# One gathered column per step made by matrix products in the last two edge passes of a four-layer graph network

### Which function is being tuned?

```python
# third layer: h is x @ W by heads, (N, 4, 32)
e = e_src[src] + e_dst[dst]
e = jnp.where(e >= 0, e, 0.2 * e)
e_max = jnp.maximum(jax.ops.segment_max(e, dst, N), 0.0)
exp_e = jnp.exp(e - e_max[dst])
alpha = exp_e / (jax.ops.segment_sum(exp_e, dst, N)[dst] + 1e-10)
out = jax.ops.segment_sum(alpha[..., None] * h[src], dst, N)
...
# fourth layer
msgs = edge_weight[:, None] * x[row]
agg = jax.ops.segment_sum(msgs, col, N)
h = (agg + x) @ W1.T + b1 + agg * x @ W2.T + b2
out = jax.nn.leaky_relu(h, negative_slope=0.2)
```

### What does the change do?

In P2 and P3, for steps 10 to 122 of 0 to 123, GpSimd fetches 12 of the 13 columns, and the thirteenth is made by TensorE. Its indices are transposed into PSUM as 2-byte codes; VectorE compares them with the codes of all 49 blocks of 128 nodes in seven instructions of 128 x 896 2-byte elements, which gives 49 one-hot matrices; TensorE multiplies these with a copy of the table in SBUF, split into three bf16 parts (3 x 132 columns in P2, 3 x 128 in P3), and accumulates 49 products into PSUM; VectorE adds the three parts with one reduction into the thirteenth column. The compares for step n+1 stand in step n: in P2 ahead of the wait for the exponentials, in P3 behind the product and ahead of the scan. The table is loaded and split by DMA, ScalarE and VectorE in the first eight steps of each pass. At the end of P3 a tile that the split table overwrote is loaded again from device memory.

```diff
+GB = 7
+NGB = 7
+CODE = 8192
+FROM_PE, UPTO_PE = 10, IT - 1
+COLS_PE = UPTO_PE - FROM_PE
...
-                return K * (IT // 2)
+                return K * (IT // 2) - sum(n % 2 == b for n in range(FROM_PE, UPTO_PE)) * (self.cols > 0)
...
+            q.cols = COLS_PE if q in (P2, P3) else 0
...
+            def pair(i, by_pool):
                 for b in range(2):
                     g_.wait_ge(*q.on(f"free{b}", i + 1))
                     if q is P1:
                         g_.wait_ge(q.own(f"next{b}"), i + 1)
                     g_.sem_inc(S("pool_go"), 1)
-                    for k in range(K):
+                    for k in range(by_pool[b]):
                         g_.indirect_dma_start(to[b][:, k, 0:wd_s], None, q.tabs, bass.IndirectOffsetOnAxis(ap=ix_s[b][:, k:k + 1], axis=0))\
                           .then_inc(q.rows(b, 0)[0], 16)
 
-            with g_.Fori(0, IT // 2) as i:
-                pair(i)
+            if not q.cols:
+                with g_.Fori(0, IT // 2) as i:
+                    pair(i, (K, K))
+                return
+            with g_.Fori(0, FROM_PE // 2) as i:
+                pair(i, (K, K))
+            with g_.Fori(FROM_PE // 2, UPTO_PE // 2) as i:
+                pair(i, (K - 1, K - 1))
+            pair(UPTO_PE // 2, (K - 1, K))
...
+        def split_sp(sp, q, c):
+            f = q.tabs.shape[1]
+            if c:
+                sp.wait_ge(*rest(q, c - 1))
+            else:
+                for nm in q.needs:
+                    sp.wait_ge(S(nm[0]), nm[1])
+            sp.dma_start(split_h(f), q.tabs[c * GB * P:(c + 1) * GB * P, :].rearrange("(j p) w -> p j w", p=P)).then_inc(S("split_in"), 16)
...
+        def split_act(act, q, n):
+            f = q.tabs.shape[1]
+            if 0 < n <= NGB:
+                act.wait_ge(*rest(q, n - 1))
+                nc.scalar.copy(chunk(q, n - 1)[:, :, 1, :], split_r(f)).then_inc(S("split_act"), 1)
+            if n < NGB:
+                act.wait_ge(*loaded(q, n))
+                nc.scalar.copy(chunk(q, n)[:, :, 0, :], split_h(f)).then_inc(S("split_act"), 1)
+        def split_dve(v, q, n):
+            f = q.tabs.shape[1]
+            if 0 < n <= NGB:
+                v.wait_ge(*middle(q, n - 1))
+                nc.vector.tensor_tensor(chunk(q, n - 1)[:, :, 2, :], split_r(f), chunk(q, n - 1)[:, :, 1, :], ALU.subtract).then_inc(S("split_dve"), 1)
+            if n < NGB:
+                v.wait_ge(*high(q, n))
+                if n:
+                    v.wait_ge(*low(q, n - 1))
+                nc.vector.tensor_tensor(split_r(f), split_h(f), chunk(q, n)[:, :, 0, :], ALU.subtract).then_inc(S("split_dve"), 1)
...
+        def source_codes():
+            return psB[:, 2, :].bitcast(BF16)[:, 0:NGB * P].rearrange("p (g e) -> p g e", e=P)
+        def column_ps(q):
+            f = q.tabs.shape[1]
+            return psB[:, 3, 0:3 * f]
+        def taken_dve(v, q, n):
+            k = n - FROM_PE
+            v.wait_ge(*column_made(q, k))
+            nc.vector.tensor_reduce(gathered_rows(q)[n % 2][:, K - 1, :], column_ps(q).rearrange("p (u f) -> p f u", u=3), AX.X, ALU.add)\
+              .then_inc(S("cols_dve"), 1)
+        def hots_dve(v, q, n):
+            k = n - FROM_PE
+            v.wait_ge(*laid_out(q, k))
+            if k:
+                v.wait_ge(*column_made(q, k - 1))
+            for g in range(NGB):
+                nc.vector.tensor_tensor(hots[g], source_codes()[:, g, :].unsqueeze(1).to_broadcast([P, GB, P]), node_codes, ALU.is_equal)\
+                  .then_inc(S("cols_dve"), 1)
+        def columns_pe(pe, q):
+            def lay(n):
+                for g in range(NGB):
+                    ins = nc.tensor.transpose(source_codes()[:, g, :], codes[:, g, n:n + 1].to_broadcast([P, P]), ident_b)
+                ins.then_inc(S("cols_pe"), 1)
+            def column(n):
+                k = n - FROM_PE
+                if k:
+                    pe.wait_ge(*column_taken(q, k - 1))
+                for g in range(NGB):
+                    pe.wait_ge(*hot_made(q, k, g))
+                    for j in range(GB):
+                        a = g * GB + j
+                        ins = nc.tensor.matmul(column_ps(q), hots[g][:, j, :], q.split[:, a].rearrange("p u f -> p (u f)"), start=(a == 0), stop=(a == NN - 1))
+                ins.then_inc(S("cols_pe"), 1)
+            pe.wait_ge(*low(q, NGB - 1))
+            lay(FROM_PE)
...
+            for n in range(FROM_PE, UPTO_PE):
+                column(n)
+                if n + 1 < UPTO_PE:
+                    lay(n + 1)
...
                 v.wait_ge(*q.rows(b, gathered(q, i, b)))
+                if q.cols and FROM_PE <= n < UPTO_PE:
+                    taken_dve(v, q, n)
+                if q.cols and FROM_PE <= n < UPTO_PE:
+                    v.wait_ge(*column_taken(q, n - FROM_PE))
...
+                    if q.cols and FROM_PE <= n + 1 < UPTO_PE:
+                        hots_dve(v, q, n + 1)
                     v.wait_ge(*q.on("decay", n + 1))
...
                 if q is not PB:
                     leave()
+                if q is P3 and FROM_PE <= n + 1 < UPTO_PE:
+                    hots_dve(v, q, n + 1)
+                if q.cols and n <= NGB:
+                    split_dve(v, q, n)
                 c.wait()
...
+                    if q.cols and n <= NGB:
+                        split_act(act, q, n)
                     if q is PB:
                         (payload_turn_act if b else payload_act)(act, i)
                     act.wait_ge(*q.on("scanned", n + 1))
...
+                    if q is P3 and q.cols and last and not b:
+                        sp.wait_ge(*column_made(q, COLS_PE - 1))
+                        sp.dma_start(h3_all, x3_t[0:NN * P, :].rearrange("(j p) w -> p j w", p=P)).then_inc(S("split_in"), 16)
                     pass_store(sp, q, i, b)
...
+            v.wait_ge(S("split_in"), 16 * NGB * len(splitting) + 16)
...
+            columns_pe(pe, P2)
             carry_pe(pe, P2)
+            columns_pe(pe, P3)
             carry_pe(pe, P3)
```

More of the change, by code:

```diff
@@ L296, in graph_layers_kernel @@
         payT = hst[:, :, :].rearrange("p j d -> p (j d)")[:, 0:PT * P].rearrange("p (k r) -> p k r", r=P)
+        flat = lambda a: a.rearrange("p a b -> p (a b)")
+        hot = lambda a, k: a[:, k * GB * P // 2:(k + 1) * GB * P // 2].bitcast(BF16).rearrange("p (j e) -> p j e", e=P)
+        hT_flat = flat(hT[:, :, :])
+        hots = [hot(tab_flat, 0), hot(tab_flat, 1), hot(tab_flat, 2), hot(hT_flat, 0), hot(hT_flat, 1), hot(oth_i[0], 0), hot(oth_i[0], 1)]
+        codes = flat(restart[0][:, :, :])[:, 0:NGB * IT].rearrange("p (g n) -> p g n", n=IT)
+        node_codes = hot(zero_t, 0)
+        stat_flat = stat[:, :, :, :].rearrange("p j a h -> p (j a h)")
+        ident_b = stat_flat[:, 0:P // 2].bitcast(BF16)
+        split_h = lambda f: tab_flat[:, 0:GB * f].rearrange("p (j f) -> p j f", f=f)
+        split_r = lambda f: hT_flat[:, 0:GB * f].rearrange("p (j f) -> p j f", f=f)
         psrow_src = [stat[:, :, :, :].rearrange("p j a h -> p (j a h)")[:, b * K * 12:(b + 1) * K * 12] for b in range(2)]
@@ L378, in graph_layers_kernel @@
             q.turned_ps = near_ps[:, 1024:2048] if q.early else near_ps[:, 0:1024]
+            q.cols = COLS_PE if q in (P2, P3) else 0
+        splitting = [q for q in passes if q.cols]
+        ROWS_AT = 3 * FM * (K + 1) + 2 * K * 144
+        for q in splitting:
+            f = q.tabs.shape[1]
+            q.split = region[:, 0:NN * 3 * f // 2].bitcast(BF16).rearrange("p (j u f) -> p j u f", u=3, f=f)
+            q.rows_at = [work[:, ROWS_AT + b * K * f:ROWS_AT + (b + 1) * K * f].rearrange("p (t w) -> p t w", w=f) for b in range(2)]
+            assert ROWS_AT + 2 * K * f <= WORK
+        SPLIT_END = NN * 3 * (D + 4) // 2
+        if P2.cols:
+            P2.zt = region[:, SPLIT_END:SPLIT_END + 4 * (K + 1)]
+            P2.dwide, P2.wwide = hT_flat[:, 0:1024], tab_flat[:, 0:1024]
         few = PB.F * (K + 1)
@@ L1378, in gathered_rows @@
         def gathered_rows(q):
+            if q.cols:
+                return q.rows_at
             return rows_3 if q is P3 else rows_s
@@ L1388, in pass_pool @@
                 g_.indirect_dma_start(head[:, 0:q.HF], None, q.tabd, bass.IndirectOffsetOnAxis(ap=head_i[q.o][:, 0:1], axis=0)).then_inc(q.s("head_in"), 16)
-            def pair(i):
+            def pair(i, by_pool):
                 for b in range(2):
@@ L1395, in pair @@
                     g_.sem_inc(S("pool_go"), 1)
-                    for k in range(K):
+                    for k in range(by_pool[b]):
                         g_.indirect_dma_start(to[b][:, k, 0:wd_s], None, q.tabs, bass.IndirectOffsetOnAxis(ap=ix_s[b][:, k:k + 1], axis=0))\
                           .then_inc(q.rows(b, 0)[0], 16)
-            with g_.Fori(0, IT // 2) as i:
-                pair(i)
+            if not q.cols:
[7 more added lines that the diff above has]
+            pair(UPTO_PE // 2, (K - 1, K))
         def gathered(q, i, b):
```

(51 more changed lines are left out.)

### What does the profiler show before the change?

How to read it: one execution, slowest core, us unless ns; L and a number is a source line. 1 busy time by engine, 2 the same in 40 slices (tenths; PEclk the granted TensorE clock), 3 DMA queues, 4 the chain that set the end, 5 groups by cost and what they waited for, 6 DMA issues and landing times.

```text
span 11412.8 us, 38375 instructions
## 1 busy us (share of the span) xinstructions
PE 966.1 (8%) x3312; PEld 683.9 (6%) x3312; DVE 7214.1 (63%) x6971; ACT 5414.6 (47%) x6326; POOL 8190.6 (72%) x8632
## 2 busy tenths in 40 slices
PE   4122222221000000030000001000000000000001
PEld 3111111110000000010000000000000000000001
DVE  8845555553888888869999997454444543333333
ACT  6244444442666666546776765333333333333332
POOL 2177777777777777667777776777777767777776
PEclk8555565555555555565555555555555555555555
DMA  8756666663666666646666665334343333333333
GB/s 305 275 194 203 202 206 200 205 202 109 215 211 216 210 216 211 197 149 223 224 221 226 220 225 160 96 110 113 110 113 112 111 95 103 106 104 106 106 103 97
DMA packets 792042, 1943.01 MB, mean 170 GB/s; under 512 B 214042, under 2 KB 425974, under 8 KB 791381
## 3 DMA queue, kind: packets, MB, share of 16 engines
q1 hardware_dynamic: 459788, 1126.04, 28.0%
q0 software_dynamic: 331904, 814.65, 25.4%
q10 hardware_dynamic: 144, 0.41, 0.0%
HBM read 1201.70 MB, written 738.73 MB: 170 GB/s over the span
## 4 chain that ended last, share of the span: by engine, by line
POOL 61%; issue 24%; DVE 7%; DMA 4%; ACT 2%; PE 1%; POOLq 0%; SPq 0%; DVEq 0%; ACTq 0%
POOL region L1397 58%; DMA region<-x,ix_s 2%; DVE psR L1535 2%; POOL work L1830 1%; DVE region L670 1%; DVE region L671 1%; DVE psB L1452 1%; DVE work L1550 1%; DVE psR L1543 0%; DMA region<-h,ix_s 0%; POOL start_rows_by_dst L1150 0%; POOL start_ed L986 0%; ACT work L1644 0%; PE psR L773 0%; POOL start_rows_by_src L1145 0%
## 5 line engine op out<-in xcount | busy, mean ns | idle before, releaser
L1550 DVE TENSOR_TENSOR_SCAN work<-work,psR 128x1792 f32<-128x1792 f32 (+2 forms) x496 | 1971.3, 3974 | 92.5 <-DVE ix_s L1471 56.4
L1397 POOL DMA_INDIRECT region<-x,ix_s x1612 | 1521.3, 944 | 502.4 <-issue 459.5
L1397 POOL DMA_INDIRECT region<-qm,ix_s x1612 | 1524.2, 946 | 492.6 <-issue 489.8
L1397 POOL DMA_INDIRECT region<-kv,ix_s x1612 | 1524.2, 946 | 491.0 <-issue 484.3
L1397 POOL DMA_INDIRECT region<-h,ix_s x1612 | 1521.6, 944 | 491.2 <-issue 487.8
L1397 POOL DMA_INDIRECT region<-k,ix_s x1612 | 1521.3, 944 | 491.2 <-issue 490.9
L1568 ACT COPY work<-region 128x1664 f32<-128x1664 f32 (+1 forms) x496 | 1162.3, 2343 | 1303.4 <-DMA region<-start_rows_by_dst 771.4
L1452 DVE TENSOR_TENSOR_SCAN psB<-psB,work 128x1792 f32<-128x1792 f32 (+1 forms) x496 | 1485.1, 2994 | 396.6 <-ACT psB L1581 350.5
L1644 ACT COPY work<-work 128x1664 f32<-128x1664 f32 (+2 forms) x496 | 1539.2, 3103 | 0.0
L1643 ACT COPY psR<-work 128x128 f32<-128x128 f32 (+2 forms) x496 | 189.3, 382 | 2463.7 <-DVEq L1551 2463.7
L1480 DVE TENSOR_TENSOR work<-region,psB 128x1664 f32<-128x1664 f32 x372 | 702.1, 1887 | 809.4 <-DMA region<-k,ix_s 528.1
(11 more groups left out here) (339 smaller groups left out, 5064.0 us busy)
## 6 DMA issues: line engine op xcount, KB each, us to landing
region<-start_rows_by_dst SPq DMA_DIRECT2D x248, 832.0 KB, 6.8
state_p<-work SPq DMA_DIRECT2D x124, 936.0 KB, 4.8
state_p<-work SPq DMA_DIRECT2D x124, 884.0 KB, 3.8
region<-start_rows_by_src SPq DMA_DIRECT2D x124, 832.0 KB, 8.6
start_rows_by_dst<-zero_t SPq DMA_DIRECT2D x62, 1664.0 KB, 7.6
state_pA<-work SPq DMA_DIRECT2D x124, 832.0 KB, 4.9
state_p<-work SPq DMA_DIRECT2D x124, 832.0 KB, 3.5
start_rows_by_src<-zero_t SPq DMA_DIRECT2D x1, 59904.0 KB, 163.6
```

The source lines that it names most:

```text
L1397: g_.indirect_dma_start(to[b][:, k, 0:wd_s], None, q.tabs, bass.IndirectOffsetOnAxis(ap=ix_s[b][:, k:k + 1], axis=0))\
L1550: c.do(nc.vector.tensor_tensor_scan(q.st[:, 0:F * (K + 1)], decay_at(q, b)[:, 0:F * (K + 1)], summed[:, 0:F * (K + 1)], 0.0, ALU.mult, ALU ...
```

### How long did it take before?

| what | before |
|---|---|
| time, median of 3 runs | 11405.72 us (11404.9 to 11406.47) |
| the profiled execution's own time | 11414.88 us |
| its span | 11412.8 us |
| GpSimd busy | 8190.6 us (72%) |
| VectorE busy | 7214.1 us (63%) |
| ScalarE busy | 5414.6 us (47%) |
| TensorE busy | 966.1 us (8%) |
| share of the chain that ended last: GpSimd, issue, VectorE, DMA | 61%, 24%, 7%, 4% |

### Did it help?

Change in run time: -2.4%.

The changed kernel takes 11134.88 us (median of 4 runs, 11133.31 to 11136.38); the kernel before, on the same chip, 11406.09 us. The ratio is 0.9762, with a 95% interval of 0.9745 to 0.9779. That is 271 us less; 11185 us was forecast.

What follows compares the result with a forecast made beforehand. The prediction took GpSimd's issue of 13 gathers, 16.2 us a step, as the bound where the change acts. It summed 11406 - 141 (P3) - 90 (P2) + 10 (splitting and reloading) = 11185 us, between 11110 and 11460 us.

Steps and rivals of the forecast that it cites:

- The forecast for the last pass: P3: VectorE waits 10 us a step, so compares and reduction fit and the full 141 us is gained.
- The forecast for the third layer's pass: P2: VectorE's loop becomes about 15.4 us a step, so the pass gains 0.8 x 113 = 90 us.
- splitting and reloading: Preparing the split table and reloading the overwritten tile: claimed to cost about 10 us.
- The price of a compare: VectorE in P2: 0.56 us a compare at the 2-byte pace, 3.9 us for seven, 1.7 us of it waiting anyway.
- The forecast's rival: P2: compares at the 4-byte pace, 1.0 us each, make the loop 18.6 us, kernel 11546 us; slower given 0.22.
- TensorE's clock: TensorE's 49 products: 8.1 us at 2.4 GHz, 16.2 us at 1.2 GHz; some 10 us counted on, hidden.

### Why was the prediction right, and which term was too small?

**Main cause.** The two last passes are bound by GpSimd's issue of gathers, 1.25 us each (0.944 us and a gap of 0.305 us), before and after. The change takes 113 gathers out of each pass, worth 282 us, and the kernel became 271 us shorter. In the third layer's pass VectorE's loop now stands level with that issue. With all 13 gathers put back and every other part of the change left in, the kernel took 1.0006 times the time before; with 12 gathers and the column not made at all, 0.9760, against 0.9762 for the change itself. So the gain is the gathers' issue, and the added work, about 1000 us of VectorE and 2400 us of TensorE, is hidden. The bytes fetched do not set the cost: the second layer's pass, which the change does not touch, fetches rows of 256 floats, twice the last pass's, and before the change its 1612 gathers took as long each and spanned 2014.1 us, against 2011.2 us in the last pass.

```profile
L1397 POOL DMA_INDIRECT region<-kv,ix_s x1612: 942/946/967, 5011.4 to 7025.5; - x180
```

**The forecast for the last pass held.** The full 141 us were expected and 135 us came. Of the missing 6 us the trace shows the place: eight gathers near the pass's start, thirteen apart, took 1.75 us in place of 0.94 us, 6.5 us together.

**The forecast for the third layer's pass was the mis-sized term.** It was to gain 90 us, from a VectorE loop of 15.4 us a step that would end behind GpSimd's 15.0 us. It gained 141 us: the loop measured 14.98 us from scan to scan, level with 12 gathers of 1.249 us. Two pieces had been taken too long: the compares took 0.53 us each where 0.56 us was taken, 3.7 us for seven in place of 3.9, and product, index copy and scan took 6.16 us where 6.3 us was read off; the other pieces were 0.1 us shorter together. The loop lay close to the issue's 15.0 us, under which it costs nothing, so that an error of 0.4 us in 15.4 us decided over some 50 us of gain. For splitting and reloading 10 us was allowed, without a row to show it; some 6 us came, in the last pass. The two terms are 55 us together, and the medians lie 50 us below the forecast; the other 5 us are less than the 9 us by which the profiled execution of the kernel before lies above its median, and are not placed.

**The price of a compare was the step that the forecast hung on, and it held.** It was taken from a one-input instruction with 2-byte output, 0.62 ns an element, beside 1.14 ns for a product with two 4-byte inputs; it measured 0.59 ns. That it came so close was luck in part, as those two rows do not show that 2-byte elements make the difference. An instruction with one input and 4-byte elements throughout took the same 1.00 us in the kernel before:

```profile
L1187 DVE TENSOR_SCALAR region<-region 128x1612 int32<-128x1612 int32 x1 | 1.0, 1000 | 0.1
```

What shows the price is the compare itself: 0.53 us at a step of one element, 1.04 us at a step of two, with the same 2-byte elements and results. The Trainium skill says in "VectorE: DVE Perf Modes", in "What auto-detection actually checks", that the engine handles two elements at a time if every tensor is 16-bit with a step of one. The trace agrees, with 0.53 against 1.04 us. The tier table of the same page has an instruction with two tensors at one element a cycle if any operand is in PSUM; these compares read their codes from PSUM and ran at a step of one at twice their pace at a step of two, and the measurement decides.

**The forecast's rival was real and was sized well.** At 1.0 us a compare the loop was to be 18.6 us and the kernel 11546 us, slower than before. With the compares made to run at 1.04 us, the step was 18.5 us and the kernel took 1.0106 times the time before, about 11527 us on the chip of the result. The last pass stayed at its 1876 us.

**TensorE's clock.** TensorE does nothing in these passes before, at a granted clock of 0.50; with the change the mean is 0.81 from the third layer's first gather to its last. In one step of the third layer's pass, 21 products that begin behind an idle 3.5 us took 5.37 us, 0.26 us each, and a part of them ran at the lower of the two levels (1.2 GHz): the granted clock was 0.50 from 8013.0 to 8014.5 us. The next two groups of 14 took 2.52 us each, 0.18 us a product, at the higher (2.4 GHz), with a granted clock of 1.00. From the first product's start to the last one's end that is 10.1 us, where 10 us was counted on. It is hidden because the compares stand early in the step: with them moved behind the product, the same VectorE work made a step of 18.5 us in the mean, in which VectorE waited 3.7 us a step for the column and 1.7 us for the exponentials, and the kernel took 1.0105 times the time before.

**What stays open.** The loop of VectorE and ScalarE and GpSimd's issue are level in the third layer's pass, so a second column by TensorE would not pay there as it stands; that was not tried.

### What carries over to other kernels?

Where an engine's issue of small transfers sets the step, count the transfers: each one removed is worth its issue time, as long as the loop of the other engines stays under what is left. Work the loop out as a chain of durations from one scan to the next, with the waits on other engines in it, and not as a sum of busy time. Then place what is added where that chain waits anyway and where its result has the longest time to arrive; here the place alone was worth 386 us (the third layer's gathers span 2256.6 us with the compares behind the product, 1870.2 us ahead of it), and a step of two elements in the compares in place of one cost 396 us.

### What did the runs show of the hardware?

A VectorE compare of 128 x 896 2-byte elements took 0.53 us at a step of one element, 1.04 us at a step of two, and 4.0 us at a step of 128 elements, or 256 bytes, each from one start to the next. A factor of two was expected of any other step; the larger step cost seven and a half times the time. The Trainium skill says in "SBUF — State Buffer", in "Door 1: The DMA port swizzle", that SBUF has lines of 16 bytes and that each access that crosses to a new one pays a penalty. The runs fit it: eight elements share a line at a step of one and four at a step of two, and none do at 128. But the order with the step of 128 also has runs of only 7 elements and one input that stands still within a run, and no run separates these from the step.

In the last pass, eight gathers took 1.75 us where 0.94 us is usual. The timeline of the changed kernel shows each of them beside a subtraction of VectorE that splits the table and has both of its inputs in SBUF; this is the first:

```profile
9174.58 1.09 DVE L1533 TENSOR_TENSOR hT<-tab,region 128x896 f32<-128x896 f32 x1
9174.74 1.75 POOL L1427 DMA_INDIRECT work<-x,ix_s  x1 [0.30 <-DVEq L1639]
```

The gather took 0.81 us longer than others do. All eight began 0.15 or 0.16 us after such a subtraction. In the third layer's pass the gathers beside these subtractions began 0.06 to 0.22 us before them, or over 1.0 us into their 1.1 us, and took the usual 0.94 us. The Trainium skill says in "SBUF — State Buffer", in "Who interferes with whom", that a VectorE instruction with two SBUF inputs contends with a GpSimd instruction that reads SBUF. These pairs fit that rule, and no run took them apart.
